# Three attention layers: a step table with the splits and copies at other steps, three score banks instead of two, and the product of probabilities and values in two steps

## The diff under test

- Scores go round three PSUM banks (0, 1, 5; the last head of a batch takes bank 1), and wait for the row maximum of the head that had the bank before.
- A group of four heads is multiplied by the values in two steps: the first 128 keys in one, the other 128 in the next. All groups use bank 4; the first two are copied out by ScalarE at step 15, the other two by VectorE at step 7 of the next batch, and the group after each copy waits for it.
- The eight splits lie at steps 4, 6, 7, 8, 10, 12, 13 and 14 instead of 0, 2, ..., 14; the values at 9 and 11 instead of 11 and 13.
- The bias of layer 0 has two buffers, and that of the next batch is made at steps 3 and 5 instead of its own step 0. The last step of VectorE (projected result to X) is two steps. VectorE's last two batches are unrolled out of its loop.

```diff
@@ -140,6 +140,7 @@
         w_now = Pf[:, 1948:1950].bitcast(U32)
 
 
+        biasB = arena[:, 2560:3072].rearrange("p (q k) -> p q k", q=TPB)
         KTa = arena[:, 0:4096].rearrange("p (c t) -> p c t", c=DC)
         Va = arena[:, 4096:8192].rearrange("p (t d) -> p t d", t=TT)
 
@@ -378,6 +379,10 @@
         def keys_of(layer, qt):
 
             return P if layer == 1 and qt == 0 else SEQ
+
+
+        SBANKS = [(0, 1, 5)[k % 3] for k in range(NH - 1)] + [1]
+        SBACK = [min(d for d in range(1, NH) if SBANKS[(k - d) % NH] == SBANKS[k]) for k in range(NH)]
 
         def width(layer):
             return SEQ + P if layer == 1 else 2 * SEQ
@@ -494,15 +499,15 @@
 
         def scores_pe(pe, layer, b, k, r):
             s = att[layer]
-            reached(pe, s.sm, b, NH, k - 1)
+            reached(pe, s.sm, b, NH, k - SBACK[k] + 1)
             q, kk = QK[0:KR, r, 0, k % 8 * DC + k // 8, :], QK[0:KR, r, 1, k % 8 * DC + k // 8, :]
             for qt in range(TPB):
                 n = keys_of(layer, qt)
-                mm = pe.matmul(psum[:, k % 2, qt * SEQ:qt * SEQ + n], q[:, qt * P:(qt + 1) * P], kk[:, 0:n],
+                mm = pe.matmul(psum[:, SBANKS[k], qt * SEQ:qt * SEQ + n], q[:, qt * P:(qt + 1) * P], kk[:, 0:n],
                                start=True, stop=True)
             mm.then_inc(s.s, 1)
 
-        def max_dve(dve, layer, b, k):
+        def max_dve(dve, layer, b, k, r=0):
             s = att[layer]
             if layer == 2:
                 dve.wait_ge(s.s, b * (NH // 2) + k // 2 + 1)
@@ -515,8 +520,8 @@
             dve.sem_inc(waited, 1)
             for qt in range(TPB):
                 n = keys_of(layer, qt)
-                ins = dve.tensor_tensor_reduce(Srow[:, k % RS, qt, 0:n], psum[:, k % 2, qt * SEQ:qt * SEQ + n],
-                                               biasL[:, qt, 0:n], -1.0, 3.0e38, ALU.add, ALU.min,
+                ins = dve.tensor_tensor_reduce(Srow[:, k % RS, qt, 0:n], psum[:, SBANKS[k], qt * SEQ:qt * SEQ + n],
+                                               (biasB if layer == 0 and r else biasL)[:, qt, 0:n], -1.0, 3.0e38, ALU.add, ALU.min,
                                                nmax[:, k % RS, qt:qt + 1])
             ins.then_inc(s.sm, 1)
 
@@ -602,31 +607,39 @@
             dve.tensor_copy(PTb[:, k % TS, :, :], psum[:, 2 + k % 2, :].rearrange("p (k q) -> p k q", k=TPB)
                             ).then_inc(s.pt, 1)
 
-        def pv_pe(pe, layer, b, r, g):
+        def pv_pe(pe, layer, b, r, g, kt):
 
             s = att[layer]
-            pe.wait_ge(s.p, b * NH + QUAD * g + QUAD)
-            if g == 0:
-                pe.wait_ge(s.v, b * TPB + TPB)
-            if g % 2 == 0:
-                reached(pe, s.oc, b, 2, g // 2 - 1)
-            for kt in range(TPB):
-                for j in range(QUAD):
-                    k = QUAD * g + j
-                    q0 = P if layer == 1 and kt else 0
-                    p0 = 2 * P if kt else 0
-                    mm = pe.matmul(psum[32 * j:32 * j + 32, 4 + g // 2, g % 2 * SEQ + q0:g % 2 * SEQ + SEQ],
-                                   Vpad[:, r, kt, k, :],
-                                   PTb[:, k % TS, :, :].rearrange("p a t -> p (a t)")[:, p0:p0 + SEQ - q0],
-                                   start=(kt == 0), stop=(kt == TPB - 1), skip_group_check=True)
-            mm.then_inc(s.av, 1)
-
-        def ocopy_dve(dve, layer, b, half):
+            if kt == 0:
+                pe.wait_ge(s.p, b * NH + QUAD * g + QUAD)
+                if g == 0:
+                    pe.wait_ge(s.v, b * TPB + TPB)
+                if g % 2 == 0:
+                    reached(pe, s.oc, b, 2, g // 2)
+            for j in range(QUAD):
+                k = QUAD * g + j
+                q0 = P if layer == 1 and kt else 0
+                p0 = 2 * P if kt else 0
+                mm = pe.matmul(psum[32 * j:32 * j + 32, 4, g % 2 * SEQ + q0:g % 2 * SEQ + SEQ],
+                               Vpad[:, r, kt, k, :],
+                               PTb[:, k % TS, :, :].rearrange("p a t -> p (a t)")[:, p0:p0 + SEQ - q0],
+                               start=(kt == 0), stop=(kt == TPB - 1), skip_group_check=True)
+            if kt == TPB - 1:
+                mm.then_inc(s.av, 1)
+
+        def ocopy_act(act, layer, b):
+
             s = att[layer]
-            dve.wait_ge(s.av, b * QUAD + 2 * (half + 1))
-            reached(dve, s.ot, b, 1, 0)
-            dve.tensor_copy(OTs[:, 2 * half:2 * half + 2, :], psum[:, 4 + half, :].rearrange("p (g t) -> p g t", g=2)
-                            ).then_inc(s.oc, 1)
+            act.wait_ge(s.av, b * QUAD + 2)
+            reached(act, s.ot, b, 1, 0)
+            act.activation(OTs[:, 0:2, :], psum[:, 4, :].rearrange("p (g t) -> p g t", g=2), ACT.Copy
+                           ).then_inc(s.oc, 1)
+
+        def ocopy_dve(dve, layer, b):
+
+            s = att[layer]
+            dve.wait_ge(s.av, b * QUAD + QUAD)
+            dve.tensor_copy(OTs[:, 2:4, :], psum[:, 4, :].rearrange("p (g t) -> p g t", g=2)).then_inc(s.oc, 1)
 
         def otrans_pe(pe, layer, b):
 
@@ -688,28 +701,29 @@
                                    start=(c == 0), stop=(c == DC - 1))
             mm.then_inc(s.wo, 1)
 
+        def yb_dve(dve, layer, b):
+            s = att[layer]
+            dve.wait_ge(s.wo, b + 1)
+            dve.tensor_tensor(xtmp[:, :, :], psum[:, 6, :].rearrange("p (q d) -> p q d", q=TPB),
+                              bo_bc[:, {1: 0, 3: 2}[layer], :].unsqueeze(1).broadcast_to([P, TPB, D]), ALU.add
+                              ).then_inc(s.fin, 1)
+
         def xadd_dve(dve, layer, b):
-
             s = att[layer]
             xb = X[:, bs(b, TPB), :]
-            if not layer:
+            if layer:
+                dve.wait_ge(s.fin, b + 1)
+                dve.scalar_tensor_tensor(out=xb, in0=xtmp[:, :, :], scalar=tg[:, layer:layer + 1], in1=xb,
+                                         op0=ALU.mult, op1=ALU.add).then_inc(x_upd, 1)
+            else:
                 dve.wait_ge(s.yn, b + 1)
                 dve.tensor_tensor(xb, xtmp[:, :, :], xb, ALU.add).then_inc(x_upd, 1)
-                return
-            dve.wait_ge(s.wo, b + 1)
-            y = psum[:, 6, :].rearrange("p (q d) -> p q d", q=TPB)
-            bo = bo_bc[:, {1: 0, 3: 2}[layer], :]
-            dve.tensor_tensor(xtmp[:, :, :], y, bo.unsqueeze(1).broadcast_to([P, TPB, D]), ALU.add).then_inc(s.fin, 1)
-            dve.wait_ge(s.fin, b + 1)
-            dve.scalar_tensor_tensor(out=xb, in0=xtmp[:, :, :], scalar=tg[:, layer:layer + 1], in1=xb,
-                                     op0=ALU.mult, op1=ALU.add).then_inc(x_upd, 1)
-
 
         own_bias = sem("bias0")
         PV_AT01 = T_LAG + QUAD
-        OCOPY_AT = (PV_AT01 + QUAD, PV_AT01 + 3 * QUAD - NH)
-        OTRANS_AT = OCOPY_AT[1] + 1
-        YNORM_AT, YTRANS_AT, WO_AT = OTRANS_AT + 1, OTRANS_AT + 3, OTRANS_AT + 5
+        SPLIT_AT = (4, 6, 7, 8, 10, 12, 13, 14)
+        OCOPY_AT = (PV_AT01 + QUAD + 2, PV_AT01 + 3 * QUAD - NH + 2)
+        OTRANS_AT, YNORM_AT, YTRANS_AT, WO_AT, YB_AT, XADD_AT = 8, 9, 11, 12, 13, 14
 
         def att_step_pe(pe, layer, b, pair, r, k, cur, prev):
             if cur:
@@ -719,12 +733,12 @@
                 scores_pe(pe, layer, b, k, r)
             if cur if k >= T_LAG else prev:
                 trans_pe(pe, layer, b, k - T_LAG)
-            if (k - PV_AT01) % QUAD == 0 and (cur if k >= PV_AT01 else prev):
-                g = (k - PV_AT01) // QUAD
+            if (k - PV_AT01) % QUAD < TPB and (cur if k >= PV_AT01 else prev):
+                g, kt = (k - PV_AT01) // QUAD, (k - PV_AT01) % QUAD
                 if g >= 0:
-                    pv_pe(pe, layer, b, r, g)
+                    pv_pe(pe, layer, b, r, g, kt)
                 else:
-                    pv_pe(pe, layer, b - 1, 1 - r, QUAD + g)
+                    pv_pe(pe, layer, b - 1, 1 - r, QUAD + g, kt)
             if prev and k == OTRANS_AT:
                 otrans_pe(pe, layer, b - 1)
             if prev and layer and k == YTRANS_AT:
@@ -739,41 +753,50 @@
                 diff_act(act, layer, b, k - 1)
             if prev and layer and k == YTRANS_AT:
                 ycopy_act(act, layer, b - 1)
+            if cur and k == OCOPY_AT[0]:
+                ocopy_act(act, layer, b)
+
+        def bias0_dve(dve, b, r, qt):
+
+            dve.tensor_tensor((biasB if r else biasL)[:, qt, :], causal0[:, qt, :], maskf[:, bs(b)], ALU.mult
+                              ).then_inc(own_bias, 1)
 
         def att_step_dve(dve, layer, b, pair, r, k, cur, prev):
             if cur:
                 if layer == 0 and k == 0:
-                    reached(dve, att[0].sm, b, NH, 0)
-                    for qt in range(TPB):
-                        ins = dve.tensor_tensor(biasL[:, qt, :], causal0[:, qt, :], maskf[:, bs(b)], ALU.mult)
-                    ins.then_inc(own_bias, 1)
-                    dve.wait_ge(own_bias, b + 1)
```

(34 more changed lines are left out.)

## The computation

```python
# layer 0: q = layernorm(x), k = v = ctx
scores = einsum('hbqd,hbkd->hbqk', q, k) / sqrt(16)
weights = softmax(scores - 999999.0 * (mask & causal))
out = where(queries_mask, einsum('hbqk,hbkd->hbqd', weights, v), 0)
# layer 1: q, k, v projected; strictly causal (first key always allowed)
probs = softmax(where(mask, -inf, q @ k.T / sqrt(16)))
out = (probs @ v) @ Wo.T + bo
# layer 3: q and k normalised, q scaled per head; a bias of 256 x 256
attn = softmax(einsum('bhqd,bhkd->bhqk', q, k) + attn_bias)
out = (attn @ v) @ Wo + bo
# each: x = x + tanh(g_xattn[layer]) * out, then the feed-forward layer
```

## Where the time went without the edit

| | before |
|---|---|
| median of three runs | 2800.93 us |
| profiled execution | 2796.09 us |
| its span | 2794.3 us |
| TensorE busy | 2335.8 us (84%) |
| VectorE busy | 1097.3 us (39%) |
| ScalarE busy | 952.9 us (34%) |
| GpSimd busy | 646.0 us (23%) |
| L518, bias and maximum, x768 | 265.9 us |
| L501, scores, x768 | 148.6 us |
| L535, subtraction on GpSimd, x128 | 136.6 us |

### Profiler output for the unedited kernel

One profiled execution on the slowest core, in us unless ns is written; L12 is line 12 of the kernel. 1 busy time (PEld: TensorE's weight loads), 2 busy tenths in 40 slices (PEclk: granted clock), 3 DMA queues, 4 the chain that ended last, 5 costly groups with the idle time before them and its releaser, 6 DMA issues.

```text
span 2794.3 us, 39835 instructions
## 1 busy us (share of the span) xinstructions
PE 2335.8 (84%) x12748; PEld 1710.8 (61%) x12748; DVE 1097.3 (39%) x3421; ACT 952.9 (34%) x2221; POOL 646.0 (23%) x855
## 2 busy tenths in 40 slices
PE   3887587899999948999988799999996599539992
PEld 2564365557777735666665566688883266428882
DVE  5787467312221244554545511110006567502212
ACT  2774366111111114544445211122223277302220
POOL 2762385310000040000000040000005176141004
PEclk7998799799999978999999799999998799769996
DMA  6680674113444440000000210045542466035554
GB/s 140 110 183 17 96 120 77 59 53 118 180 172 158 176 129 28 1 1 1 0 1 1 79 68 32 0 165 190 193 158 68 67 104 101 2 138 189 201 180 124
DMA packets 134384, 271.34 MB, mean 97 GB/s; under 512 B 14096, under 2 KB 118588, under 8 KB 125696
## 3 DMA queue, kind: packets, MB, share of 16 engines
q1 hardware_dynamic: 115840, 117.65, 19.6%
q0 software_dynamic: 18432, 152.33, 14.7%
HBM read 214.04 MB, written 56.36 MB: 97 GB/s over the span
## 4 chain that ended last, share of the span: by engine, by line
PE 68%; DVE 7%; POOL 7%; DMA 7%; issue 6%; ACT 4%; DVEq 0%; SPq 0%; POOLq 0%; ACTq 0%
PE psum L1701 17%; PE psum L1712 12%; PE psum L1512 7%; PE psum L1526 6%; PE psum L1001 3%; PE psum L1046 2%; PE psum L1113 2%; DMA parts<-HT 2%; PE psum L558 2%; PE psum L1061 2%; DMA arena<-yrows,Srow 2%; PE psum L618 2%; POOL arena L1671 2%; PE psum L847 2%; PE psum L994 2%
## 5 line engine op out<-in xcount | busy, mean ns | idle before, releaser
L1701 PE MATMUL psum<-arena 128*128 128x256 f32 x2224 | 496.4, 382 | 7.0 <-DMA arena<-in_f3r,Srow 4.6
L1701 PEld LDWEIGHTS psum<-arena 128*128 128x128 f32 x2224 | 416.7, 191 | 79.1 <-issue 16.4
L1712 PE MATMUL psum<-arena 128*128 128x256 f32 x1504 | 348.2, 384 | 0.0
L1712 PEld LDWEIGHTS psum<-arena 128*128 128x128 f32 x1504 | 275.3, 190 | 54.5 <-issue 22.3
L518 DVE CUSTOM_DVE_ANT_0 Srow<-psum,biasL 128x256 f32<-128x256 f32 (+1 forms) x768 | 265.9, 397 | 106.8 <-PE psum L501 100.1
L1767 DVE TENSOR_TENSOR arena<-arena,psum 128x256 f32<-128x256 f32 x224 | 94.3, 421 | 481.0 <-ACT arena L1745 481.0
L571 ACT ACTIVATE PTb<-psum 128x512 f32<-128x512 f32 (+1 forms) x384 | 209.9, 557 | 123.0 <-PE psum L558 120.6
L558 PE MATMUL psum<-ident,Srow 128*128 128x128 f32 x1408 | 226.1, 280 | 27.5 <-POOL Srow L532 11.5
L501 PE MATMUL psum<-arena 96*128 96x256 bf16 (+1 forms) x768 | 148.6, 277 | 94.8 <-DMA arena<-parts 65.3
L1654 POOL COPY Srow<-Srow 128x1 uint32 (+1 forms) x64 | 11.8, 184 | 934.3 <-ACT arena L1726 484.6
L1745 ACT ACTIVATE arena<-psum 128x256 f32<-128x256 f32 x224 | 85.6, 382 | 345.7 <-PE psum L1701 331.5
(11 more groups left out here) (262 smaller groups left out, 3193.2 us busy)
## 6 DMA issues: line engine op xcount, KB each, us to landing
arena<-parts SPq DMA_DIRECT2D x288, 128.0 KB, 5.9
arena<-xrows SPq DMA_DIRECT2D x64, 256.0 KB, 2.8
yrows<-arena SPq DMA_DIRECT2D x64, 256.0 KB, 2.1
parts<-HT SPq DMA_DIRECT2D x32, 384.0 KB, 3.1
parts<-arena SPq DMA_DIRECT2D x16, 384.0 KB, 3.2
xrows<-arena SPq DMA_DIRECT2D x1, 5888.0 KB, 22.5
arena<-in_f2s SPq DMA_DIRECT2D x2, 2180.0 KB, 11.0
arena<-in_w SPq DMA_DIRECT2D x6, 512.0 KB, 3.8
```

The source lines that it names most:

```text
L1701: mm = pe.matmul(psum[0:w, bank + n % 2, 0:GT], wv[:, kc, k * P:k * P + w], XT[:, s, kc, :], start=(kc == 0), stop=(kc == DC - 1))
L1712: mm = pe.matmul(psum[:, 4 + s, t * D:(t + 1) * D], hidT[0:w, k, t * P:(t + 1) * P], d[0:w, k, :], start=(k == 0), stop=(k == nf - 1))
```

## Measured

The kernel now needs 1.2% less time.

The kernel after took 2771.27 us (median of four runs, 2761.71 to 2774.57) against 2803.04 us before: a ratio of 0.9883, 95% interval 0.9858 to 0.9908. The profiled execution after took 2774.57 us, with a span of 2772.8 us. Executions of one kernel differ by up to 19 us (18 of the kernel before: 2788.02 us at a mean granted clock of 0.923 to 2807.22 us at 0.918), and the two profiled ones lie 21.5 us apart where the medians lie 31.8 apart.

What follows compares the result with a forecast made beforehand. It took no engine as full in the attentions' steady batches, with hand-over filling the rest, GpSimd's write wait worst. Savings of 20 us (wait), 6 (third bank) and 3 (bias, copy), about 29, gave 2772 us, range 2748 to 2795.

Steps and rivals of the forecast that it cites:

- main term: Three attentions: without GpSimd's 3.3 us wait for the write, 1.3 us saved in each of five batches of three layers, 20 us.
- the period of the batches without splits: Layer 0: a batch with no splits left takes 18.75 us, taken as the new period instead of 20.05 us.
- the new steps alone: GpSimd's splits: first split at step 4 instead of 0; four to five steps of about 1.2 us cover the 3.3 us write.
- the denser load: GpSimd: eight splits and six subtractions in twelve steps, about 15 us of work in 14; the five-step lag should hold the backlog.
- The product in two steps: TensorE, product of probabilities and values: splitting it adds no matmuls and only fills gaps; no gain of its own was counted.
- Third bank: Score loads in layers 0 and 1: acts on 49.5 us of waits for the row maximum; 6 us counted.
- Bias and copy: Bias product taken off the head of a batch and the copy moved to ScalarE: may give 3 us.
- The way to slower: TensorE waits for copies at shared bank (48 us), or GpSimd's burst outruns the lag: near 2820 us; slower given 0.07.

## Looking back

### Why the prediction came out right in total, and where its steps were off

**The main cause.** Before the change GpSimd, at its first split of each batch, stood about 3.3 us until the write of the parts before had landed, and the subtractions of the next heads stood behind it. Without this wait the kernel is about 19 us faster, which is most of the 31.8 us that the change gained. This was shown in two ways: with nothing but a second buffer for the parts, so that this wait falls away at the old steps, the three attentions took 456.1 us instead of 476.5 from first to last score, and the kernel 2780.99 us against 2800.10 (ratio 0.9921, 0.9897 to 0.9945); with the whole change but the splits at their old steps, the wait was there again, 39.1 us in layer 0 (23.3 of them at its start), and 22.1 of the 25.5 us that the change had saved in those layers came back (2790.57 us against 2771.27). The forecast had this as its main term, 20 us, and that size was met, but not in the way that it was worked out.

**It was spread otherwise than said.** The forecast took 1.3 us in each of five batches of three layers, with the period of the batches without splits, 18.75 us, as the new one; but those batches lack the work of the splits and not only the wait. With the wait gone and the splits at their old steps, the fourth to sixth batch took 19.4 to 19.8 us in layer 0 (20.0 to 20.1 before), 18.0 to 18.3 in layer 1 (19.1 to 19.2 before) and 20.85 in layer 3, as before, where TensorE was at 55.56 of 60 us already. Instead, 16.2 of the 20.4 us lie in the first three of each layer's eight batches. So that 20 us came out is in part luck.

The clock may have a part in it. Three of the four stretches in which the clock fell to 0.50 inside these layers before (from 102.6, 341.6 and 2249.6 us) lie in these first batches too, within a few us behind a wait of GpSimd; TensorE was busy 2.96 of 6.00 us ahead of the second (335 to 341 us) and 3.44 of 6.00 ahead of the third (2243 to 2249). The kernel after has one such stretch, and the kernel with only the second buffer also one, without any wait. How much of the gain of the first batches is the wait itself and how much the clock is not shown.

**That the new steps alone would bring it: wrong.** The forecast let the new table of steps (the first split at step 4 instead of 0) take the wait away, and the lag of five steps between scores and transposes absorb the denser load. Put alone into the kernel before, the steps removed the wait and brought 13.9 us of the layers' sum (kernel 0.9959, 0.9940 to 0.9978), in layer 0 2.1 us of 158.0, where one batch was 2.7 us longer than the one before it as the clock fell in it. What held layer 0 then is settled only in part. Each of three other parts, undone singly in the kernel after, costs layer 0 some: the third score bank 4.4 us, the product in two steps 6.3, the early bias 3.5. Together that is more than the 9.2 us between the new steps alone and the whole change, so they overlap, and each is the difference of two single profiled executions. The waits of VectorE at its copies are not it: moved two steps later they vanished, and layer 0 stayed at 155.9 us.

**The product in two steps was counted as nothing: wrong.** The forecast said that it adds no matmuls and only fills gaps. With the product in one step again, all else as after, the kernel took 2783.23 us (0.9944, 0.9925 to 0.9963), 12 us more by the medians, and the three layers 15.0 us more. The number of matmuls is the same, but 16 of them in one step keep TensorE 1.07 us from the next scores, and eight 0.64. In layer 3, where a product lies beside the projection, the period is then 21.66 us instead of 20.69, and TensorE stands more, not less: it waits 13.1 us for the other engines between 2245 and 2350 us instead of 4.1. The missed term and the overrated new steps lean to opposite sides, so that the total of 29 us stood near the measured 31.8 is in part luck. The parts do not add up to it: undone one by one, the steps cost 19.3 us of the kernel's time, the product 12.0 and the third bank 3.7.

**Third bank: about right.** 6 us were said; two banks instead of three in the kernel after cost 4.8 us of the layers' sum and 3.7 us of time, the latter within the intervals. The score loads' wait for the row maximum in layers 0 and 1, 49.5 us before, is 26.6 us after and 37.5 with two banks, so the third bank took 10.9 us of waiting away and gained less than half of that.

**Bias and copy: said to be 3 us.** The bias product alone, put back to the head of its batch in the kernel after, costs layer 0 3.5 us; the kernel's time does not show it (2769.56 us). The move of a copy to ScalarE, VectorE's last step in two and its unrolled batches were not tried alone.

**The way to slower did not come.** One bank for both halves of the product was feared to make TensorE wait for the copies. In the waits after, the product waits for ScalarE's exponential and its own issue, and no wait for a copy shows; and the transposes wait 3.4 us for GpSimd in layer 1, where they waited 13.6 before, so the burst of splits did not outrun the lag.

**The repeated gap.** GpSimd's gap of 2.8 to 4.4 us at the head of five batches of layer 0 was one buffer for the parts, and a second one removed it (20.4 us of the three layers). The Trainium skill, on its page "Perfetto Trace Analysis", section "Optimization Strategy", reads the same gap repeating for a stretch, on the engine that should be saturated, as a possible sign that there is not enough room for the next tile, by buffer count or tile size. The trace agrees on the buffer count, though GpSimd was busy only 48.11 of 60 us there (100 to 160 us).

### What to carry to other kernels

A wait that stands at the same place of every batch on an engine that is far from full can still cost time, when the work behind it in that engine's order feeds the others. It is not worth its length times its number, nor the difference to a batch that lacks the work too: with the wait gone a steady batch became about 1 us shorter in layer 1, 0.2 to 0.6 in layer 0 and no shorter in layer 3, where TensorE was nearly full, and the first batches gave most. A second buffer removed it without touching the order (20.4 us of the three layers); moving the work alone gave 13.9. A group of matmuls in one step is priced by how long it keeps the other engines' work away, and not by their number alone: half of it in each of two steps was worth 12 us here. Test the parts of a change both alone and undone from the whole: the steps were worth 13.9 us alone and 22.1 undone.

### What the runs showed that was not expected

Behind layer 3 the profiled execution after loses 4.4 us (from the last score to the end 410.2 us against 405.8). The chain there shows the same matmuls of the feed-forward layer that follows (its router, with the weights `wr`) at two speeds. Before:

```profile
2413.94 1.69 PE psum L1288 x16
2415.63 0.93 PE psum L341 x8
```

After:

```profile
2388.09 3.21 PE psum L1314 x16
2391.30 1.80 PE psum L342 x8
```

And the busy time by stretch, with the granted clock third from the right, before and after:

```profile
2407.00:2413.00 6.00, 3.03 (x12) 2.28 (x12) 4.37 (x16) 4.58 (x10) 0.00 (x0) 0.50 0.00 0
2413.00:2420.00 7.00, 6.85 (x62) 6.85 (x62) 2.21 (x4) 2.06 (x5) 0.00 (x0) 0.97 0.00 0
```

```profile
2381.00:2387.00 6.00, 3.05 (x13) 2.31 (x13) 4.55 (x16) 4.52 (x9) 0.00 (x0) 0.50 0.00 0
2387.00:2394.00 7.00, 7.00 (x34) 7.00 (x35) 1.21 (x2) 1.19 (x2) 0.00 (x0) 0.50 0.00 0
```

In both kernels TensorE was about half idle in the 12 us ahead (busy 6.25 and 6.10 us), at a granted clock of 0.50; in the one the clock rose as the router began, in the other it stayed at 0.50 through the stretch. Two groups of 16 and two of 8 at the lower clock cost 2 x 1.52 + 2 x 0.87 = 4.8 us, which covers the 4.4. The page "TensorE: Matmul & The Clock Gate" of the Trainium skill, section "Part 1: The HAM clock gate", lists two states in its table, 1.2 and 2.4 GHz; the halved clock and the doubled durations agree. The change alone does not decide it: the kernel after with the splits at their old steps shows the quick router too and ends 406.1 us after its last score, while the eight profiled kernels without it end 409.1 to 415.2 us after theirs. Why the clock rises in one execution and not in another is not shown. So 4 to 5 us of a kernel's time can come from such a stretch far behind the change, and for the smaller parts of this change the spans of the layers are read beside the medians, with their own stretches at half clock in mind.
